# Edge aggregation of a graph layer: one-hot scatter in blocks of 50 nodes instead of 125

### Which function is being tuned?

```python
N, E, D = 1250, 20000, 512            # nodes, edges (sorted by dst), features
h   = layernorm(x)
m   = relu(concat(h[src], edge_attr) @ W1.T + b1) @ W2.T + b2
agg = segment_sum(m, dst, num_segments=N)
x   = x + gru_and_batchnorm(h, agg)   # gates from agg @ W_ih.T and h @ W_hh.T
x   = x + ffn_block(layernorm(x))     # routed spatial and temporal attention, cross attention, MLP
```

### What does the change do?

A window holds 50 nodes (`SW`) instead of 125, so the one-hot, the products' columns, the node sums' update and the edge counts all go by 50 columns, and up to 25 rounds are possible for a group. The packed word is written as two 16-bit halves, the window's start in the low one and the rounds in the high one, with five bits for the count. The product of ones after a group's rounds goes, and with it the semaphore `s_group` and ScalarE's wait for it.

```diff
@@ -46,6 +47,8 @@
 GE = 4
 NG = ET // GE
 GW = GE * P
+SW = 50
+NR = N // SW
 KD = D // 128
 H = 8
 HD = D // H
@@ -423,8 +426,8 @@
         ATT_END = [dict(u=x["u0"] + len(x["units"]) * H, a=x["a0"] + len(x["maxima"]) * H, p=x["p0"] + NC * H // 2)
                    for x in ATT]
         E_TWINS = (twin[0], twin[3])
-        BASE, WORD = 16, 2048
-        WORD_MIN, WORD_MAX = (BASE * 16 + 1) * WORD, ((NG * NT + BASE) * 16 + NT) * WORD + N
+        BASE = 16
+        WORD_MIN, WORD_MAX = (BASE * 32 + 1) << 16, ((NG * NR + BASE) * 32 + NR) * 65536 + N
         S_BANKS, M_BANKS, O_BANKS = (7, 0, 1, 2), (5, 6), (3, 4)
         NS = len(S_BANKS)
 
@@ -836,25 +839,24 @@
             def scatter(n):
 
                 word = pe.value_load(win[:, n:n + 1], min_val=WORD_MIN, max_val=WORD_MAX)
-                rounds = ((word >> 11) & 15).with_bounds(min_val=1, max_val=NT)
-                earlier = word >> 15
+                rounds = ((word >> 16) & 31).with_bounds(min_val=1, max_val=NR)
+                earlier = word >> 21
                 pe.wait_ge(e_lo, (n + 1) * (GE // 2) + GE // 2)
                 with pe.Fori(0, rounds) as j:
                     pe.wait_ge(s_oh, earlier + j + 1)
                     pe.wait_ge(s_add, earlier + j)
                     for q in range(GE):
-                        has = members[:, n % 2, bass.ds(j * GW + q * P, P)]
+                        has = members[:, n % 2, bass.ds(j * GE * SW + q * SW, SW)]
                         for r in range(2):
                             for k in range(KD):
-                                pe.matmul(bank[2][:, k * P:(k + 1) * P],
+                                pe.matmul(bank[2][:, k * SW:(k + 1) * SW],
                                           relu[:, n % 2 * GE + q, r, k * 128:(k + 1) * 128], has,
                                           start=(q == 0 and r == 0 and k == 0),
                                           stop=(q == GE - 1 and r == 1 and k == KD - 1), skip_group_check=True)
                     for q in range(GE):
-                        has = members[:, n % 2, bass.ds(j * GW + q * P, P)]
-                        mm = pe.matmul(bank[5][:, 0:P], all16, has, start=(q == 0), stop=(q == GE - 1))
+                        has = members[:, n % 2, bass.ds(j * GE * SW + q * SW, SW)]
+                        mm = pe.matmul(bank[5][:, 0:SW], all16, has, start=(q == 0), stop=(q == GE - 1))
                     mm.then_inc(s_mm, 1)
-                pe.matmul(bank[4][0:P, 0:1], ident16[0:P, 0:P], ones16[:], start=True, stop=True).then_inc(s_group, 1)
 
             group(0)
             for n in range(NG):
@@ -1210,8 +1212,6 @@
                 act.activation(eah[:, n % 2, :], eas[:, n % 2, :], ACT.Copy).then_inc(ea_hi, 1)
 
             def relus(n):
-                if n >= 2:
-                    act.wait_ge(s_group, n - 1)
                 for p in range(GE // 2):
                     act.wait_ge(e_mm, n * (GE // 2) + p + 1 + GE // 2)
                     at = n % 2 * GE + 2 * p
@@ -1444,18 +1444,17 @@
             dve.tensor_reduce(gw[:, 0:1], grp_f, AX.X, ALU.min)
             link(dve.tensor_reduce(gw[:, 1:2], grp_f, AX.X, ALU.max))
             link(dve.tensor_tensor(gw[:, 2:3], gw[:, 1:2], gw[:, 0:1], ALU.subtract))
-            link(dve.tensor_scalar(gw[:, 3:12], node_id[0:NG, P:N:P], gw[:, 2:3], None, ALU.is_le))
-            link(dve.tensor_reduce(gw[:, 12:13], gw[:, 3:12], AX.X, ALU.add))
+            link(dve.tensor_scalar(gw[:, 32:32 + NR - 1], node_id[0:NG, SW:N:SW], gw[:, 2:3], None, ALU.is_le))
+            link(dve.tensor_reduce(gw[:, 12:13], gw[:, 32:32 + NR - 1], AX.X, ALU.add))
             dve.tensor_scalar(gw[:, 20:21], gw[:, 12:13], 1.0, None, ALU.add).then_inc(win_s, 1)
             dve.wait_ge(win_s, 2)
             link(dve.tensor_scalar(gw[:, 24:25], bank[7][0:NG, 0:1], float(BASE), None, ALU.add))
-            link(dve.scalar_tensor_tensor(out=gw[:, 25:26], in0=gw[:, 24:25], scalar=16.0, in1=gw[:, 20:21],
+            link(dve.scalar_tensor_tensor(out=gw[:, 25:26], in0=gw[:, 24:25], scalar=32.0, in1=gw[:, 20:21],
                                           op0=ALU.mult, op1=ALU.add))
-            link(dve.tensor_scalar(gw[:, 26:27], gw[:, 20:21], -float(P), float(N), ALU.mult, ALU.add))
+            link(dve.tensor_scalar(gw[:, 26:27], gw[:, 20:21], -float(SW), float(N), ALU.mult, ALU.add))
             link(dve.tensor_tensor(gw[:, 26:27], gw[:, 26:27], gw[:, 0:1], ALU.min))
-            link(dve.scalar_tensor_tensor(out=gw[:, 27:28], in0=gw[:, 25:26], scalar=float(WORD), in1=gw[:, 26:27],
-                                          op0=ALU.mult, op1=ALU.add))
-            dve.tensor_copy(gwi[:, 0:1], gw[:, 27:28]).then_inc(win_s, 1)
+            dve.tensor_copy(gwh[:, 0:1], gw[:, 26:27])
+            dve.tensor_copy(gwh[:, 1:2], gw[:, 25:26]).then_inc(win_s, 1)
 
             def h_norm(c):
                 t0, t1 = X_TILES[c]
@@ -1535,19 +1534,19 @@
             def span(n):
 
                 word = dve.value_load(win[:, n:n + 1], min_val=WORD_MIN, max_val=WORD_MAX)
-                return ((word & (WORD - 1)).with_bounds(min_val=0, max_val=N - P),
-                        ((word >> 11) & 15).with_bounds(min_val=1, max_val=NT), word >> 15)
+                return ((word & 2047).with_bounds(min_val=0, max_val=N - SW),
+                        ((word >> 16) & 31).with_bounds(min_val=1, max_val=NR), word >> 21)
 
             def nodes(base, j):
 
-                return bass.ds((base + j * P).with_bounds(min_val=0, max_val=N - P), P)
+                return bass.ds((base + j * SW).with_bounds(min_val=0, max_val=N - SW), SW)
 
             def belonging(n, base, rounds):
 
                 with dve.Fori(0, rounds) as j:
-                    dve.tensor_tensor(members[:, n % 2, bass.ds(j * GW, GW)].rearrange("p (q n) -> p q n", q=GE),
-                                      node_id[:, nodes(base, j)].unsqueeze(1).to_broadcast([P, GE, P]),
-                                      dst16[:, n * GE:(n + 1) * GE].unsqueeze(2).to_broadcast([P, GE, P]),
+                    dve.tensor_tensor(members[:, n % 2, bass.ds(j * GE * SW, GE * SW)].rearrange("p (q n) -> p q n", q=GE),
+                                      node_id[:, nodes(base, j)].unsqueeze(1).to_broadcast([P, GE, SW]),
+                                      dst16[:, n * GE:(n + 1) * GE].unsqueeze(2).to_broadcast([P, GE, SW]),
                                       ALU.is_equal).then_inc(s_oh, 1)
 
             def adds(n, base, rounds, earlier):
@@ -1556,9 +1555,9 @@
                     dve.wait_ge(s_mm, earlier + j + 1)
                     dve.wait_ge(s_add, earlier + j)
                     at = cols(5)[:, :, nodes(base, j)]
-                    dve.scalar_tensor_tensor(out=at, in0=bank[2][:, 0:KD * P].rearrange("p (k n) -> p k n", k=KD),
+                    dve.scalar_tensor_tensor(out=at, in0=bank[2][:, 0:KD * SW].rearrange("p (k n) -> p k n", k=KD),
                                              scalar=1.0 / SG, in1=at, op0=ALU.mult, op1=ALU.add)
-                    dve.tensor_tensor(cntr[:, nodes(base, j)], bank[5][0:1, 0:P], cntr[:, nodes(base, j)],
+                    dve.tensor_tensor(cntr[:, nodes(base, j)], bank[5][0:1, 0:SW], cntr[:, nodes(base, j)],
                                       ALU.add).then_inc(s_add, 1)
 
             dve.wait_ge(win_io, 32)
```

More of the change, by code:

```diff
@@ L33 @@
 I32 = mybir.dt.int32
+I16 = mybir.dt.int16
 U32 = mybir.dt.uint32
@@ L196, in program @@
         grp_f = page[7][0:NG, GW:2 * GW]
-        gw = page[7][0:NG, 1000:1032]
+        gw = page[7][0:NG, 2000:2064]
         gwi = page[7][0:NG, 1040:1041].bitcast(I32)
+        gwh = page[7][0:NG, 1040:1041].bitcast(I16)
         tri = page[7][0:NG, 1100:1100 + 2 * NG].rearrange("p (a n) -> p a n", a=2)
@@ L250, in program @@
         s_add = sem("s_add")
-        s_group = sem("s_group")
         agg_done = sem("agg_done")
```

### What did one profiled run look like?

How to read it: one execution, slowest core, us unless ns; L and a number is a source line. 1 busy time by engine, 2 the same in 40 slices (tenths; PEclk the granted TensorE clock), 3 DMA queues, 4 the chain that set the end, 5 groups by cost and what they waited for, 6 DMA issues and landing times.

```text
span 1961.8 us, 43286 instructions
## 1 busy us (share of the span) xinstructions
PE 1717.7 (88%) x14784; PEld 1134.4 (58%) x14784; DVE 1120.2 (57%) x1836; ACT 828.0 (42%) x1473; POOL 992.5 (51%) x1061
## 2 busy tenths in 40 slices
PE   3799999989995798999999988888889999669998
PEld 2366666635554455667664656664466677335565
DVE  6556666540048456888853557764578887773200
ACT  2233333232110634667664345552266677055300
POOL 5666666461300332888973027772068887584000
PEclk9799999989996599999999999999999999869999
DMA  4566666510000421122111013223021221320000
GB/s 114 140 176 172 176 177 173 136 49 22 22 0 36 175 58 34 35 47 54 45 48 50 20 36 74 60 74 129 26 55 28 55 48 35 117 70 22 0 26 26
DMA packets 79615, 139.26 MB, mean 71 GB/s; under 512 B 31192, under 2 KB 37114, under 8 KB 78695
## 3 DMA queue, kind: packets, MB, share of 16 engines
q1 hardware_dynamic: 40810, 76.66, 15.4%
q0 software_dynamic: 35840, 41.15, 7.9%
q10 hardware_dynamic: 2800, 19.20, 2.6%
HBM read 93.16 MB, written 12.80 MB: 54 GB/s over the span
## 4 chain that ended last, share of the span: by engine, by line
PE 70%; DVE 15%; DMA 5%; issue 4%; ACT 2%; SPq 2%; POOL 1%; DVEq 0%; ACTq 0%; POOLq 0%
PE twin L748 17%; PE twin L1002 8%; PE twin L776 7%; DVE mxs L1716 6%; PE twin L826 6%; PE twin L1030 6%; PE twin L970 5%; PE twin L849 4%; PE twin L832 4%; PE twin L942 3%; PE twin L1095 3%; PE twin L896 3%; DMA pages<-pages 3%; DVE pages L1708 2%; SPq L544 2%
## 5 line engine op out<-in xcount | busy, mean ns | idle before, releaser
L1716 DVE TENSOR_REDUCE mxs<-twin 125x1 f32<-125x500 f32 (+2 forms) x544 | 328.8, 640 | 94.5 <-PE twin L970 93.7
L748 PE MATMUL twin<-pages,slots 128*128 128x500 f16 (+1 forms) x1872 | 344.5, 347 | 29.1 <-DVE pages L1422 6.9
L1002 PE MATMUL twin<-pages 128*125 128x500 f16 (+7 forms) x1312 | 317.4, 340 | 41.7 <-DVE pages L1708 35.5
L748 PEld LDWEIGHTS twin<-pages,slots 128*128 x1872 | 185.4, 99 | 188.5 <-issue 48.1
L717 POOL TENSOR_TENSOR pages<-scratch,pages 125x500 f16<-125x500 f32 (+1 forms) x237 | 265.5, 1127 | 18.3 <-ACT pages L1306 3.8
L688 POOL DMA_INDIRECT pages<-proj_d,turns x160 | 198.8, 1242 | 110.0 <-PE twin L832 58.2
L1422 DVE TENSOR_TENSOR pages<-scratch,pages 128x500 f32 (+1 forms) x156 | 115.9, 751 | 206.4 <-ACT pages L1152 202.9
L715 POOL CAST pages<-scratch 125x500 f16<-125x500 f32 x181 | 108.9, 601 | 241.8 <-ACT scratch L1301 241.7
L668 POOL TENSOR_SCALAR stage<-stage 128x512 f32<-128x512 f32 x113 | 83.2, 737 | 281.7 <-DMA stage<-in_spinT 154.2
L970 PE MATMUL twin<-pages 128*125 128x500 f16 (+3 forms) x624 | 179.1, 346 | 36.7 <-DMA pages<-pages 18.1
L1218 ACT ACTIVATE pages<-twin 125x1024 f16<-125x1024 f32 x80 | 81.9, 1024 | 204.7 <-PE twin L832 204.7
(11 more groups left out here) (200 smaller groups left out, 2721.0 us busy)
## 6 DMA issues: line engine op xcount, KB each, us to landing
pages<-pages SPq DMA_DIRECT2D x144, 156.2 KB, 2.9
pages<-in_eaT SPq DMA_DIRECT2D x40, 250.0 KB, 5.1
stage<-in_m1T SPq DMA_DIRECT2D x16, 256.0 KB, 3.1
stage<-in_m2T SPq DMA_DIRECT2D x16, 256.0 KB, 2.6
pages<-pages SPq DMA_DIRECT2D x12, 317.4 KB
turns<-pages SPq DMA_DIRECT2D x12, 317.4 KB
stage<-in_wihT SPq DMA_DIRECT2D x12, 256.0 KB, 2.7
stage<-in_whhT SPq DMA_DIRECT2D x12, 256.0 KB, 2.7
```

The source lines that it names most:

```text
L748: mm = pe.matmul(bank[c][:, 0:w], slot(u)[:, s, k, bass.ds(i * 128, 128)], split(xp)[:, r, k, n0:n0 + w], start=(m == 0), stop=(m == len(t ...
L1002: mm = pe.matmul(o, l, r, start=(m == 0), stop=(m == len(todo) - 1), skip_group_check=True)
L1716: dve.tensor_reduce(mxs[:, par, t:t + len(pieces), k0 // 500], b[0:P, 0:len(pieces) * w].rearrange("p (a n) -> p a n", a=len(pieces)), AX. ...
```

### How long did it take before?

| what | value |
|---|---|
| time, median of 3 runs | 1959.14 us (1957.15 to 1960.04) |
| the profiled execution | 1963.68 us, its span 1961.8 us |
| busy over the span | PE 88%, DVE 57%, POOL 51%, ACT 42% |
| edge stage, 250 to 300 us of the span | PE busy 48.82 us of 50 at a granted clock of 1.00; POOL 34.01; DVE 31.35; ACT 17.14 |
| 80 to 100 us, in which the first groups run | PE busy 14.24 us of 20 at a granted clock of 0.65 |
| DMA from 250 to 300 us | 0.65 of the engines' time, 175 GB/s |

### What was expected?

TensorE was taken to bound the edge stage at 7.35 us a group; savings of 0.64, 0.08 and 0.21 us made 0.93 a group, 37 us over 40 groups, so 1959 - 37 = 1922 us, range 1911 to 1936.

### Did it help?

Change in run time: +1.7%.

The changed kernel takes 1993.15 us (median of 4 runs, 1989.93 to 1995.15) against 1958.14 us before; the ratio is 1.0172, with a 95% interval of 1.0152 to 1.0192. The profiled execution's span grew from 1961.8 to 1989.3 us, by 27.5 us. In the trace the edge stage's last instruction on VectorE ends at 426.5 us instead of 399.0 us, also 27.5 us later: the whole difference of the two traces arises in that stage. (The medians lie 35 us apart; the profiled execution of before took 1963.68 us, longer than the four runs behind its median, 1957.04 to 1960.04 us, that of after 1991.45 us.)

What follows compares the result with a forecast made beforehand.

Steps and rivals of the forecast that it cites:

- 32 products save 32 x (62 - 42) ns: Edge stage's scatter products on TensorE: 50 columns cut each from 62 to the attention's 42 ns, saving 0.64 us a group.
- The product of ones, forecast as 0.21 us a group: TensorE, after a group's rounds in the edge stage: removing this product saves 0.21 us a group.
- The counting products, forecast to save 0.08 us: Edge stage on TensorE: the four counting products, 0.58 us a group, save 0.08 us with 50 columns.
- A window of 50 nodes takes one round for each group: Edge stage: about 31 nodes belong to a group, so a window of 50 needs one round and repeats no product.
- GpSimd is the next limit: Edge stage: four gathers of 1.24 us with gaps of 0.3 need 6.1 us, just below the new 6.4 us period.
- Nothing behind the stage gave or took time: After the edge stage: what follows starts earlier by the same amount, with nothing given back.
- The contrary case: Edge stage: thinner products lower the granted clock; a fifth of the stage there costs about 50 us, giving 1972; slower 0.03.

### Why was the prediction wrong?

The prediction was 1922 us, faster by 37; the kernel takes 1993, slower by 35.

**The main cause of the loss is TensorE's clock.** With products of 50 columns the granted clock falls to its lower level, 1.2 GHz, again and again in the edge stage: its mean there is 0.90 to 0.93, where the kernel before had 1.00 from 110 to 350 us. A group that meets a drop takes about 9.2 us instead of 7.5; in the profiled execution 16 of the last 37 intervals between groups are about 9 us long, 3 before, and 13 x 1.7 = 22 us of the 27.5 us by which the stage ends later is that. The rest lies in the other groups, 7.55 us each against 7.40, in which the register instructions that the next paragraph speaks of are 64 ns long instead of 55. That the columns bring the drops was shown from both sides: with the products, and the block length in their address, put back at 125 columns and all else as changed, the clock was 1.00 and the kernel took 1963.86 us (1.0013 of the kernel before, interval 0.9998 to 1.0029); with only the products of the old kernel cut to 50 columns, the clock was 0.93 and the kernel took 1981.18 us (1.0094). Before the drops TensorE was not idle: it was busy 96% of the time by the profile, with thin products that came every 62 to 68 ns, though they can follow each other every 25 ns, as they did once the address of their one-hot was fixed. A busy share does not show that. With the thin products at that fixed address the clock stayed at 0.97 to 1.00 between 150 and 300 us, and fell to a mean of 0.86 after that, from 300 to 350 us. What the clock goes by beyond this is not shown. The Trainium skill, "TensorE: Matmul & The Clock Gate", section "What's actually happening", describes two levels that follow how busy the engine has been and calls the lower one the idle state; the trace agrees on the levels, but here the lower one came with no pause between matmuls longer than 0.4 us.

**The step that failed first: "32 products save 32 x (62 - 42) ns".** The 0.64 us a group was measured as nothing: 32 products of 50 columns take 2.17 us in the changed kernel and 2.07 us in the old kernel with nothing but its products thinned, where the old kernel's products of 125 columns take 2.06 us in the median. The prediction took the attention's products as the floor, as they have the same weight load and 64 or 65 columns. (It read them as 42 ns apart from their busy time; the timeline has 31 ns.) But the attention's operands lie at fixed addresses, while each scatter product has a register instruction ahead of it, since the one-hot's address depends on the round's number. That pair sets the pitch, not the columns. With the address fixed, which takes the register instruction away and nothing else, the 50-column products came every 25 ns, and the kernel took 1907.96 us; with the address fixed in the old kernel, the 125-column products came every 56 ns and it took 1915.10 us. A saving of the forecast size exists, then, but it is reached by removing the register instruction, and the columns count only after that.

The Trainium skill, same page, section "Wait — 56ns, not 53.3ns?", gives a matmul's spacing at the upper clock as the columns over 2.4 GHz plus about 2.5 ns, by which 125 columns come to 54.6 ns, an estimate; the 56 ns measured without register instructions agree, and the 62 ns with them do not. The same section names a floor of about 25 ns, which the 25 ns measured for 50 columns meet.

**The product of ones, forecast as 0.21 us a group, saved nothing.** After the change 0.29 to 0.35 us of idle time stands ahead of the next group's first product, where a gap of 0.15 us and the product of ones had stood; from the first counting product to the next group's first product it is 0.94 us in the median, and 0.95 before. That the end of the loop sets this time, and the product had run in it, is likely but not shown by a run of its own. In the old kernel with a fixed address the same product cost 0.01 us.

**The counting products, forecast to save 0.08 us,** went from 0.58 to about 0.6 us. They have a register instruction ahead of each too, and with the address fixed at 125 columns they took 0.23 us.

**What held.** A window of 50 nodes takes one round for each group: the count of products, 1280, did not rise. GpSimd is the next limit at 6.1 us a group, as forecast: it became the chain, at 4 x 1.51 us, once the products were short. Nothing behind the stage gave or took time: the stage's end and the kernel's end moved by the same 27.5 us.

**The contrary case was the one that came true, with too small a chance.** The prediction named thinner products that lower the clock, priced them at 1972 us, and gave a slower kernel 3 in 100. It reckoned 50 us for a fifth of the stage at the lower level; measured were 17 drops, 58 us in all or about a sixth of the stage, which cost some 22 us more than the drops of the kernel before (a stretch at half the clock loses half its length, while the prediction let the same work take twice as long). Its time was too low all the same, because it set 37 us of gain against the loss, and the gain was not there.

### What carries over to other kernels?

Before pricing a thinner matmul, look in the instruction order at what stands between the products: an operand whose address comes from a loop's register puts a register instruction ahead of every product, and the products then keep their pitch however few columns they have (here 62 to 68 ns at 50 as at 125 columns). Take a floor only from products that are issued in the same way. Where the pitch stays and the columns go, look at the granted clock: here it fell to a mean of 0.90 to 0.93 although the engine was shown busy 96% of the time, and thin products with a shorter spacing kept it at 0.97 to 1.00 for most of the stage.

### What was not expected of the hardware?

A register instruction ahead of each product costs more than its own pitch shows: at 125 columns the pitch fell only from 62 to 56 ns without it, but the group fell from 7.4 to 6.39 us, as the counting products, the gap at the end of the loop and the product of ones took 0.7 us less together. And the clock fell 17 times in a stage in which TensorE was busy 96% of the time, while it stayed at 1.00 from 110 to 350 us in a kernel with the same instructions and wider operands.
